# Masked attention with residual and layer norm: in the last block of each half, both maxima ahead of the scores and normalising behind them

## The edit

In blocks 3 and 7 of every pass the order `max 0, norm, s 0, s 1, max 1` becomes `max 0, max 1, s 0, s 1, norm`. No step is added or dropped. The bank ring follows the new order, so in these blocks the steps take other banks than before.

```diff
         order.append(("max", (n, 0)))
+
+        order += [("max", (n, 1)), ("s", (n, 0)), ("s", (n, 1))] if n % 4 == 3 else [("s", (n, 0)), ("s", (n, 1)), ("max", (n, 1))]
         if n % 4 == 3:
             order.append(("norm", 0 if n > 4 else 1))
-        order += [("s", (n, 0)), ("s", (n, 1)), ("max", (n, 1))] + after.get(n, [])
+        order += after.get(n, [])
         order += [("att", n - 1)] if n else [("att_before", 7)]
```

## The program it belongs to

```python
# x (8, 1024, 256) float32, adj (8, 1024, 1024) bool, 4 heads of 64
q, k, v = split_heads(x @ Wq), split_heads(x @ Wk), split_heads(x @ Wv)
sim = jnp.einsum('bhid,bhjd->bhij', q, k) * scale
sim = jnp.where(adjacency_mask[:, None, :, :], sim, neg)
attn = jax.nn.softmax(sim, axis=-1)
out = jnp.einsum('bhij,bhjd->bhid', attn, v)   # heads joined again: 256 wide
x = _layernorm(x + (out @ Wo + bo), axis=-1)
```

## Baseline

| | before |
|---|---|
| time, median of 3 | 905.91 us (905.83 to 906.1) |
| the profiled execution's own time | 905.35 us |
| its span | 903.6 us |
| TensorE matmul busy | 860.2 us (95%) |
| GpSimd busy | 773.0 us (86%) |
| VectorE busy | 751.8 us (83%) |
| ScalarE busy | 533.4 us (59%) |
| granted TensorE clock | 0.991 of full |

### One profiled run, no edit

One profiled execution on the slowest core, in us unless ns is written; L12 is line 12 of the kernel. 1 busy time (PEld: TensorE's weight loads), 2 busy tenths in 40 slices (PEclk: granted clock), 3 DMA queues, 4 the chain that ended last, 5 costly groups with the idle time before them and its releaser, 6 DMA issues.

```text
span 903.6 us, 15620 instructions
## 1 busy us (share of the span) xinstructions
PE 860.2 (95%) x5414; PEld 436.9 (48%) x5414; DVE 751.8 (83%) x1846; ACT 533.4 (59%) x895; POOL 773.0 (86%) x512
## 2 busy tenths in 40 slices
PE   8999999999999999999999999999999999999875
PEld 3544455544454445444555445554455544554432
DVE  5788878988888978988888987988878987999865
ACT  5656664467645676456754577546774467644552
POOL 4669988889988898988988989888998889988891
PEclk9999999999999999999999999999999999999997
DMA  6101130001400023000410014100140001200011
GB/s 192 61 22 36 36 94 24 2 13 59 140 25 1 13 85 114 25 12 1 150 50 24 13 33 155 36 1 12 59 140 24 2 12 59 82 1 1 28 67 47
DMA packets 40541, 44.13 MB, mean 49 GB/s; under 512 B 1936, under 2 KB 36368, under 8 KB 40464
## 3 DMA queue, kind: packets, MB, share of 16 engines
q1 hardware_dynamic: 39920, 42.87, 15.0%
q10 hardware_dynamic: 544, 0.26, 0.1%
HBM read 34.73 MB, written 8.39 MB: 48 GB/s over the span
## 4 chain that ended last, share of the span: by engine, by line
PE 57%; DVE 25%; ACT 9%; issue 5%; POOL 3%; ACTq 0%; DVEq 0%; POOLq 0%
PE ot_ps L386 13%; PE ps L364 11%; DVE ps L572 10%; DVE ps L555 9%; ACT probs L725 8%; PE ps L403 7%; PE ot_ps L419 5%; PE ps L428 5%; PE ps L419 5%; PE ps L444 4%; PE ps L370 3%; PE ps L436 3%; POOL psums L880 2%; DVE ot L599 2%; DVE mx L572 2%
## 5 line engine op out<-in xcount | busy, mean ns | idle before, releaser
L880 POOL TENSOR_TENSOR psums<-psums,probs 128x1024 f32<-128x1024 f32 x188 | 446.4, 2374 | 21.9 <-ACT probs L725 4.0
L725 ACT ACTIVATE probs<-ps 128x512 f32<-128x512 f32 x512 | 294.6, 597 | 249.4 <-DVE ps L555 241.7
L572 DVE CUSTOM_DVE_ANT_0 ps<-ps,mask_n 128x512 f32<-128x512 f32 x512 | 341.6, 714 | 93.1 <-PE ps L403 83.7
L555 DVE SCALAR_TENSOR_TENSOR ps<-mask_t,ps 128x512 f32<-128x512 uint8 x512 | 320.9, 693 | 6.1 <-PE ps L370 6.1
L386 PE MATMUL ot_ps<-probs,v_sb 128*64 128x512 f32 x1024 | 248.1, 605 | 0.0
L364 PE MATMUL ps<-staged 64*128 64x512 f32 x1536 | 227.3, 398 | 9.3 <-ACT probs L725 9.1
L364 PEld LDWEIGHTS ps<-staged 64*128 64x128 f32 x1536 | 147.3, 186 | 47.4 <-ACT probs L725 20.1
L403 PE MATMUL ps<-staged 64*128 64x512 f32 x512 | 122.9, 471 | 1.9 <-ACT staged L736 1.5
L386 PEld LDWEIGHTS ot_ps<-probs,v_sb 128*64 128x64 f32 x1024 | 62.3, 136 | 106.3 <-issue 105.9
L403 PEld LDWEIGHTS ps<-staged 64*128 64x128 f32 x512 | 51.3, 183 | 113.0 <-issue 53.3
L370 PE MATMUL ps<-mrow,sel 64*128 64x512 f32 x512 | 104.6, 394 | 0.0
(11 more groups left out here) (74 smaller groups left out, 637.9 us busy)
## 6 DMA issues: line engine op xcount, KB each, us to landing
adj_u<-in_adj_dram SPq DMA_DIRECT2D x32, 256.0 KB, 3.2
mask_t<-in_adjt_dram SPq DMA_DIRECT2D x32, 256.0 KB, 4.0
y<-in_x_dram SPq DMA_DIRECT2D x16, 512.0 KB, 3.7
xt_sb<-in_xt_dram SPq DMA_DIRECT2D x15, 512.0 KB, 3.7
out_dram<-y SPq DMA_DIRECT2D x15, 512.0 KB, 2.9
xt_sb<-in_xt_dram SPq DMA_DIRECT2D x2, 256.0 KB, 3.5
out_dram<-y SPq DMA_DIRECT2D x2, 256.0 KB, 3.0
wv<-in_wv_dram SPq DMA_DIRECT2D x1, 256.0 KB, 6.0
```

What stands on the lines that cost most here:

```text
L555: nc.vector.scalar_tensor_tensor(out=banks[h][:], in0=mask_t[:, j, f * HALF:(f + 1) * HALF], scalar=-1.0, in1=banks[h][:], op0=ALU.add, op ...
L572: nc.vector.tensor_tensor_reduce(out=banks[h][:], in0=banks[h][:], in1=mask_n[:, i, a * HALF:(a + 1) * HALF], scale=1.0, scalar=-3.0e38, o ...
L725: nc.scalar.activation(probs[n % RING][:, h, a], banks[h][:], ACT.Exp, scale=SCALE * BIG).then_inc(S["p_ready"], 1)
L880: nc.gpsimd.tensor_tensor(out=psums[:, :, f], in0=psums[:, :, f], in1=both[:, :, a], op=ALU.add).then_inc(S["sum_done"], 1)
```

## Measured

Run time went up by 0.67%.

The kernel after took 912.55 us (median of 5 runs), the kernel before beside it 906.1 us: a ratio of 1.0067, 95% interval 1.0051 to 1.0082. The change makes the kernel slower by 6.45 us, above the predicted range, where a small gain was forecast.

The account below looks back on a forecast made before the run. TensorE was taken to bound the kernel; per batch three halves give 0.2 us, one loses 0.36, net 0.24, about 2 us over eight batches, so 904.2 us, with 900.0 to 907.5 holding it 8 times in 10.

Parts of the forecast that it names:

- the likeliest case: Whole kernel: faster by over 0.2%, chance 0.45, against 0.40 for within 0.2% and 0.15 for slower.
- The wait for the maxima goes: Ahead of the transposing: TensorE's wait for VectorE's reduction, 15.2 us over 30 halves, should go nearly altogether.
- What is won is only the transposing, done within the wait, since the leading product must then wait for normalising: At the leading product: it waits for normalising, so only the transposing's 0.24 us is won, taken as 0.2 us.
- Behind values the first scores are some 0.2 us late, which the wait absorbs: Last block behind values: the copy freeing the bank ends at 366.10, some 0.2 us late, absorbed by the wait.
- Behind a projection the bank costs 0.6 us, net 0.36 us a half: Last block behind a projection: 0.6 us bank delay exceeds the idle 0.24, so the leading product comes 0.36 us late.
- Exponentials come about 1 us later in these blocks: In the changed blocks: exponentials come about 1 us later, within ScalarE's slack.
- Some is given back in the first and last pass: First and last pass: some of the gain of about 2 us is lost again, no size given.
- The strongest way to slower: Behind values and outputs: bank waits also cost 0.6 us, each half loses 0.2 us or more, about 911 us; slower 0.15.

## Review

### Why the prediction was wrong

The kernel took 912.55 us where 904.2 was predicted; it became slower by 0.67% (0.51 to 0.82%) where somewhat faster was the likeliest case. Two causes share the loss about equally, and each alone puts the time outside the predicted range of 900.0 to 907.5 us.

The terms used below: a half's last block (block 3 or 7) is the one that the change touches, and its start is its first maxima. It ends with TensorE's attention product and one more product. Then comes the transposing of the finished maxima, which opens the next block, and behind it the leading product, which must wait for normalising. A block is "behind values", "behind an output product" or "behind a projection" by the product that closed the block before it. The scores, the maxima and the product that closes a block go to six PSUM banks, handed out in turn, and this kernel lets TensorE take a bank again only when another engine has done its work on it.

**The main cause outside the last pass is that TensorE's new order makes its scores wait for PSUM banks.** In a block behind values TensorE reached its attention product 3.21 us after the block's start, against 2.53 before: the first scores stood still for a bank until the values were copied out, the second until the first maxima were reduced. With only the maxima moved ahead the kernel took 909.36 us, a ratio of 1.0030 (1.0018 to 1.0041), and a batch 108.94 us, like the change's 108.95. With only normalising moved behind, and so TensorE's old order, it took 902.34 us, a ratio of 0.9952 (0.9935 to 0.9969), and a batch 107.60 us against 108.59 before. That TensorE's new order costs is shown by these two kernels; that it does so through the banks is read from the traces, where the scores start 0.14 to 0.15 us behind the end of the work that frees their bank.

**The second cause is the end of the last pass, about 3.0 us of the 6.7 in the span.** With the new order in the very last half alone the kernel took 910.12 us, a ratio of 1.0037 (1.0024 to 1.0050); with the change everywhere but there, 909.21 us, a ratio of 1.0030 (1.0019 to 1.0041).

Point by point:

- *The wait for the maxima goes.* Right. The 15.2 us have vanished from the waits: in a block behind values the reduction of the maxima ends at 370.74, the transposing starts at 373.94.
- *What is won is only the transposing, done within the wait, since the leading product must then wait for normalising.* The mechanism was right and was never reached in the change. Normalising ended 6.51 us after the block's start and would have let the leading product start at 6.56, as it does where only normalising moved. There the gain came out as reckoned: 0.99 us a batch, 0.25 us a half, where 0.2 was taken. In the change the product starts at 6.92, because TensorE gets there no sooner.
- *Behind values the first scores are some 0.2 us late, which the wait absorbs.* **This is the step that failed.** The first scores were late by 0.18 us, as said. But the second scores were late too, by 0.31 us: they take the banks of the block's first pair of maxima. Before, two steps of scores lay between that pair and the next user of its banks; now the second pair of maxima stands in place of one of them, at 0.33 us against 0.93, and the reduction is not over yet. A further 0.19 us lay between the second scores and the attention product, together 0.68. The transposing stood at 6.71 us, against 6.62 before with its wait, and 6.06 with TensorE's old order and no wait: the stalls used up all of the wait and the gain with it. Behind an output product, which the prediction took to be like values, the first scores were 0.35 us late and the second 0.39. Three halves of four lose 0.03 to 0.08 us where each was to win 0.2.
- *Behind a projection the bank costs 0.6 us, net 0.36 us a half.* Right mechanism: the first scores were 0.67 us late, which the prediction's own starts (421.25 less 420.58) give too and which it put at 0.6. The net came out at 0.25 us (7.10 us from the block's start to the leading product against 6.85).
- *Exponentials come about 1 us later in these blocks.* Right: 1.03 us behind values (4.24 us from the block's start, against 3.21).
- *Some is given back in the first and last pass.* **This is the second step that failed.** It was named and put at no size, and it was over half the loss: 0.68 us in one half of the first pass, where TensorE had no wait that could take up the stalls, and about 3.0 us in the last. The step left out was to ask what else is bound to the scores that normalising now stands behind. In the last half that is 6.55 us of VectorE's additions of exponentials. The output product, at 1.90 us formerly within TensorE's wait, came behind it, after a wait of 10.1 us, and took 3.68 us.
- *The strongest way to slower* named bank waits of 0.6 us behind values and outputs and about 911 us. The place was right, and the stalls are of that size: in two parts 0.49 us behind values and 0.74 behind an output product. But no such half lost 0.2 us, and the end of the last pass is not in that case at all, so that 911 lies near 912.55 is luck; and its own terms, 0.2 us in three halves and 0.36 in the fourth, add up to 7.7 us and not to 5.

The 3.7 us up to VectorE's additions are 0.85 us up to the first pass's second transposing (0.17 of it ahead of the first), 2.5 over the seven batches that follow, at 0.36 each, and 0.3 more behind them. In the last pass the transposing is only 2.15 us late at 830.79, yet GpSimd stays 3.73 to 3.78 us late from 819 to 864 (819.31 and 823.09, 838.48 and 842.24, 864.02 and 867.75) and is busy nearly throughout: VectorE's first addition waits for it (3.13 us, 1.74 before), so what TensorE regains there is worth nothing.

One experiment on the bank waits came out against what was expected. With the attention product between the maxima and the scores the transposing stood at 6.36 us, and yet the kernel took 910.57 us, a ratio of 1.0041 (1.0026 to 1.0055), since the scores then came 0.31 us too late for VectorE, normalising ended at 6.91 us and the leading product started at 6.97. So in the block behind the values the bank waits hold the leading product back in the change, and VectorE's work, 0.36 us below, is the next limit. What the stalls alone cost in the whole kernel is not shown, as no kernel had the order of the change with its banks free.

By the Trainium skill, PSUM — Partial Sum Buffer, Engine vs sequencer instructions, matmuls start and complete in program order. The trace agrees: the attention product needs none of the missing banks, and stands 0.68 us later all the same.

### What to carry to other kernels

Where buffers are handed out in a ring in the order of the steps, moving a step changes every holder behind it: list for each step in the changed block whose buffer it takes and when that is free, all of them and not only the first. A step that can move on one engine alone (here normalising, on VectorE) gives the gain without touching the ring. And look separately at the first and last rounds, where other work may be bound to the step that one moves behind.

### What the runs showed of the hardware

The output product behind the long wait took 3.68 us for the work that took 1.90 us when it ran ahead of it. The windows view of the kernel after (from:to, us, then busy us of TensorE, its weight loads, VectorE, ScalarE and GpSimd, the granted clock, the DMA share and GB/s):

```profile
877.00:886.90 9.90, 0.00 (x0) 0.00 (x0) 7.05 (x3) 0.22 (x1) 8.05 (x4) 0.73 0.11 40
886.90:891.50 4.60, 4.57 (x20) 2.42 (x22) 0.74 (x2) 0.00 (x0) 0.00 (x0) 0.50 0.00 0
891.50:896.00 4.50, 4.50 (x36) 2.39 (x34) 2.35 (x3) 1.15 (x3) 0.00 (x0) 0.96 0.00 0
```

After 9.9 us without a matmul TensorE works at a granted clock of 0.50, which is 1.2 GHz, and is at 0.96 in the next stretch. The kernel before also falls there, to 0.51 from 882.5 to 888.0 after 5.8 us without a matmul, but with the output product already done. By the Trainium skill, TensorE: Matmul & The Clock Gate, What's actually happening, the slow state is the default and activity releases the engine from it; the trace agrees, with 0.50 and then 0.96.

The slow clock is not what makes the last pass 3.0 us longer, for both kernels pay it about once. Before, it fell on the row sums, which took 5.18 us (882.63 to 887.81) against 2.59 in the kernel after (891.98 to 894.57); there it fell on the output and the attention product, which took 5.05 us (886.93 to 891.98) where the same work at the full clock takes 1.73 us (874.04 to 875.77 before) and 0.85 (894.57 to 895.42 after), together 2.6. What remains is an estimate from these numbers: 2.6 us of TensorE's work and 0.6 us for normalising now stand behind the additions.
